# Window attention of an eight-stage network: the subtraction on GpSimd, one exponential per slot, row sums from a column of ones

**Profile.** How to read it: one execution, slowest core, us unless ns; L and a number is a source line. 1 busy time by engine, 2 the same in 40 slices (tenths; PEclk the granted TensorE clock), 3 DMA queues, 4 the chain that set the end, 5 groups by cost and what they waited for, 6 DMA issues and landing times.

```text
span 1122.9 us, 43294 instructions
## 1 busy us (share of the span) xinstructions
PE 1055.2 (94%) x16362; PEld 748.7 (67%) x16362; DVE 871.3 (78%) x3183; ACT 693.7 (62%) x2459; POOL 632.7 (56%) x953
## 2 busy tenths in 40 slices
PE   6988978999999998999999999899999998899997
PEld 3436854555555546777777778688888887566765
DVE  5983668999999987889998998566667777667673
ACT  0124859999999974666666666544446665455453
POOL 6312458888888873466666666433333333465655
PEclk9996999999999999999999999999999999899999
DMA  7000000000000000000000000000000000000000
GB/s 259 1 1 1 2 2 2 0 0 0 0 0 0 0 2 2 4 0 0 0 0 0 0 0 2 2 2 2 2 2 2 2 3 1 2 12 21 12 22 20
DMA packets 11033, 10.81 MB, mean 10 GB/s; under 512 B 9392, under 2 KB 10032, under 8 KB 10800
## 3 DMA queue, kind: packets, MB, share of 16 engines
q1 hardware_dynamic: 10928, 9.35, 2.8%
HBM read 7.25 MB, written 2.10 MB: 8 GB/s over the span
## 4 chain that ended last, share of the span: by engine, by line
PE 58%; ACT 19%; DVE 11%; issue 7%; POOL 2%; DMA 0%; SPq 0%; ACTq 0%; DVEq 0%; POOLq 0%
ACT big L791 15%; PE bank L1581 10%; PE bank L1936 6%; PE bank L1955 5%; PE bank L1576 5%; DVE big L1356 3%; PE bank L159 3%; PE bank L1203 2%; PE bank L1224 2%; PE bank L1244 2%; DVE big L1392 2%; PE bank L1566 2%; PE bank L1563 2%; PE bank L1234 2%; PE bank L1195 2%
## 5 line engine op out<-in xcount | busy, mean ns | idle before, releaser
L791 ACT ACTIVATE big<-big 128x128 f32<-128x128 f32 x512 | 211.8, 553 | 2.6 <-DVE big L844 2.5
L791 ACT ACTIVATION_READ_ACCUMULATOR big<-big 128x1 f32 x512 | 164.6, 352 | 0.0
L620 POOL TENSOR_TENSOR big<-big 128x512 f32<-128x512 f32 x128 | 132.9, 1041 | 44.1 <-DVE big L833 42.9
L844 DVE CUSTOM_DVE_ANT_0 big<-bank,cst 128x128 f32<-128x128 f32 x512 | 117.9, 286 | 3.1 <-issue 2.9
L1673 POOL TENSOR_TENSOR big<-g_a,g_b 64x64 f32<-64x64 f32 x128 | 46.0, 360 | 131.5 <-DVE g_a L1660 131.5
L1075 POOL TENSOR_TENSOR big<-big 128x512 f32<-128x512 f32 x64 | 66.7, 1043 | 93.9 <-DVE big L1372 93.9
L738 PEld LDWEIGHTS bank<-cst,big 128*128 128x128 f32 x512 | 55.7, 141 | 63.7 <-POOL big L620 23.9
L1651 DVE TENSOR_TENSOR_SCAN g_t<-g_zero_r,bank 128x128 f32<-128x128 f32 x128 | 53.8, 420 | 50.6 <-ACT g_zero_r L1623 49.9
L2000 ACT ACTIVATE big<-bank 128x512 f32<-128x512 f32 x128 | 66.1, 602 | 41.7 <-PE bank L1936 41.7
L738 PE MATMUL bank<-cst,big 128*128 128x128 f32 x512 | 82.4, 283 | 6.8 <-POOL big L620 4.1
L1955 PEld LDWEIGHTS bank<-cst,big 128*64 128x64 f32 x2048 | 63.2, 138 | 18.2 <-issue 17.4
(11 more groups left out here) (283 smaller groups left out, 3038.5 us busy)
## 6 DMA issues: line engine op xcount, KB each, us to landing
cst<-consts_dram SPq DMA_DIRECT2D x1, 3364.5 KB, 14.0
out_dram<-h SPq DMA_DIRECT2D x8, 256.0 KB, 2.6
big<-x_dram SPq DMA_DIRECT2D x3, 512.0 KB, 5.7
cst<-consts_dram SPq DMA_DIRECT2D x3, 256.0 KB
big<-x_dram SPq DMA_DIRECT2D x1, 513.0 KB, 4.0
big<-consts_dram SPq DMA_DIRECT2D x4, 96.0 KB, 2.2
cst<-consts_dram SPq DMA_DIRECT2D x4, 48.0 KB, 1.9
g_ih_exchanged<-consts_dram SPq DMA_DIRECT2D x2, 96.0 KB, 5.8
```

Source lines behind the costliest of these rows:

```text
L620: nc.gpsimd.tensor_tensor(P, P, a_rs[t % 4].unsqueeze(2).to_broadcast([128, 4, 128]), ALU.mult).then_inc(a_n_r, 1)
L791: m = nc.scalar.activation(P, P, ACT.Exp, bias=a_mx[tb % 4][:, k:k + 1], scale=-1.0, accum_out=a_sm[tb % 4][:, k:k + 1])
L844: m = nc.vector.tensor_tensor_reduce(a_P[t % 4][:, 128 * k:128 * (k + 1)], scores_bank(t)[:, 128 * k:128 * (k + 1)], c("a_bias", 512 * (u ...
```

**Starting point.**

- time, median of 3 runs (lowest to highest): 1125.75 us (1123.65 to 1126.19)
- profiled execution: time, span: 1124.79 us, 1122.9 us
- busy over the span: PE, PEld: 94%, 67%
- busy over the span: DVE, ACT, POOL: 78%, 62%, 56%
- granted TensorE clock, mean of the span: 0.978
- exponentials of the windowed attention (L791), first of the costliest groups: 512, 211.8 us busy
- reads of their sums (L791): 512, 164.6 us busy
- a 128x512 exponential of a later stage (L1306), mean of one: 632 ns

**Task.**

```python
def _L0_attn_ref(x, qkv_weight, qkv_bias, proj_weight, proj_bias, bias_table):
    ...
    q, k, v = (qkv[0], qkv[1], qkv[2])
    scale = hd ** (-0.5)
    attn = jnp.einsum('whqd,whkd->whqk', q * scale, k)
    coords = jnp.arange(WINDOW)
    rel_idx = coords[:, None] - coords[None, :] + WINDOW - 1
    rpb = bias_table[rel_idx]
    attn = attn + jnp.transpose(rpb, (2, 0, 1))[None]
    ...
    attn = jax.nn.softmax(attn, axis=-1)
    out = jnp.einsum('whqk,whkd->wqhd', attn, v).reshape(Bb * nW, WINDOW, C)
    out = out @ proj_weight.T + proj_bias
...
    h = h + _L0_attn_ref(_layernorm(h, axis=-1), L0_attn_qkv_weight, ...)
```

**Change tried.** GpSimd no longer scales probabilities; it subtracts the minima, and ScalarE then takes one exponential over the whole slot, without sums. The padded values get a column of ones, so that the row sums come out of the product with the values. The head outputs of a lane are transposed to token-major (four transposes), VectorE inverts the sums there and scales, one more transpose turns the scaled outputs back, and one matmul with the plain weights projects them, in place of 8 matmuls with padded weights. ScalarE copies every transposed slot out of PSUM, where VectorE had copied every other one. VectorE adds the bias of the keys and masks them in one instruction, which GpSimd had masked. The product that nothing reads is gone; the transposes of the head outputs stand in that bank. The residual of a lane comes one lane later, and the layer norm of the last four sequences moves into the next stage.

```diff
     def stage1b_dve(v):
+        def blank_values(l):
+            heads = a_v[l].rearrange("p (h d) -> p h d", d=32)
+            nc.vector.memset(heads[:, :, 9:32], 0.0).then_inc(a_setup, 1)
+            nc.vector.memset(heads[:, :, 8:9], 1.0).then_inc(a_setup, 1)
...
-        def spread(i, l):
-            pool.wait_ge(a_k_r, i * 2 + (l + 1))
-            if l or exists(i, -1):
-                pool.wait_ge(a_sc_r, i * 8 + 4 * l)
-            nc.gpsimd.tensor_tensor(a_kz[l].rearrange("p (h k) -> p h k", h=4), a_k[l].unsqueeze(1).to_broadcast([128, 4, 128]),
-                                    a_m4[:, :].unsqueeze(2).to_broadcast([128, 4, 128]), ALU.mult).then_inc(a_kz_r, 1)
-        def normed(i, t):
-            pool.wait_ge(a_rs_r, i * 8 + (t + 1))
+        def shifted(i, t):
+            pool.wait_ge(a_mx_r, i * 8 + (t + 1))
             P = a_P[t % 4].rearrange("p (j k) -> p j k", j=4)
-            nc.gpsimd.tensor_tensor(P, P, a_rs[t % 4].unsqueeze(2).to_broadcast([128, 4, 128]), ALU.mult).then_inc(a_n_r, 1)
+            nc.gpsimd.tensor_tensor(P, P, a_mx[t % 4].unsqueeze(2).to_broadcast([128, 4, 128]), ALU.subtract).then_inc(a_sub_r, 1)
...
-            ib, tb = back(i, t, 2)
+            ib, tb = back(i, t, 1)
             if exists(ib, 0):
-                normed(ib, tb)
-            if u == 2 and exists(i, l, N2 - 1):
-                spread(i + l, 1 - l)
+                shifted(ib, tb)
             if u == 3 and exists(i, 1):
...
-        def unread(i, l):
-            pe.wait_ge(a_mx_r, i * 8 + (4 * l + 1))
-            nc.tensor.matmul(scores_bank(0), eye, c("a_bias", 0, 512), start=True, stop=True)
+        def heads_out(i, l):
+            pe.wait_ge(a_oT_r, i * 2 + (l + 1))
+            if not i_is(i, N2):
+                pe.wait_ge(a_mx_r, i * 8 + (4 * l + 1))
+            for u in range(4):
+                m = nc.tensor.transpose(heads_bank(i, l)[:, 128 * u:128 * u + 128], a_oT[l][:, 128 * u:128 * u + 128], eye)
+            m.then_inc(a_ob_r, 1)
...
+        def heads_normedT(i, l):
+            pe.wait_ge(a_on_r, i * 2 + (l - 1))
+            if exists(i, l, N2 - 1):
+                pe.wait_ge(a_kz_r, i * 2 + (l + 2))
+            if lane_back(i, l, 3):
+                pe.wait_ge(a_h_r, i * 2 + (l + 2))
+            nc.tensor.transpose(bank(3)[:, 256:384], a_on[l], eye).then_inc(a_ont_r, 1)
...
         def attended(i, t):
             l, u = t // 4, t % 4
-            if u % 2:
-                pe.wait_ge(a_pta_r, i * 4 + (t // 2 + 1))
-            else:
-                pe.wait_ge(a_ptd_r, i * 4 + (t // 2 + 1))
+            pe.wait_ge(a_pta_r, i * 8 + (t + 1))
...
@@ -707,16 +722,10 @@
         def project(i, l):
-            pe.wait_ge(a_oT_r, i * 2 + (l + 1))
+            pe.wait_ge(a_onT_r, i * 2 + (l - 2))
             pe.wait_ge(a_h_r, i * 2 + (l + 1))
-            for s in range(2):
-                for g in range(2):
-                    for half in (0, 64):
-                        m = nc.tensor.matmul(bank(3)[half:half + 64, 128 + 64 * s:192 + 64 * s],
-                                             a_oT[l][:, 128 * (2 * s + g) + half:128 * (2 * s + g) + half + 64], a_pp[:, 64 * g:64 * g + 64],
-                                             start=(g == 0), stop=(g == 1))
-            m.then_inc(a_pr_r, 1)
+            nc.tensor.matmul(bank(3)[:, 128:256], a_onT[parity(l, 1)], c("a_p"), start=True, stop=True).then_inc(a_pr_r, 1)
...
-            if u == 3 and exists(i, 0):
-                unread(i, l)
             ib, tb = back(i, t, 3)
             if exists(ib, 0):
-                pe.wait_ge(a_n_r, ib * 8 + (tb + 1))
-                if tb % 2:
-                    pe.wait_ge(a_ptd_r, ib * 4 + (tb // 2 + 1))
-                elif tb or exists(ib, -1):
-                    pe.wait_ge(a_pta_r, ib * 4 + tb // 2)
+                pe.wait_ge(a_e_r, ib * 8 + (tb + 1))
+                if tb or exists(ib, -1):
+                    pe.wait_ge(a_pta_r, ib * 8 + tb)
                 for k in range(4):
                     m = nc.tensor.transpose(bank(4)[:, 128 * k:128 * (k + 1)], a_P[tb % 4][:, 128 * k:128 * (k + 1)], eye)
                 m.then_inc(a_pt_r, 1)
+            if u == 3 and not i_is(i, N2) and lane_back(i, l, 2):
+                heads_normedT(i, l)
             ib, tb = back(i, t, 4)
             if u and exists(ib, 0):
                 attended(ib, tb)
             if u == 1 and exists(i, l, N2 - 1):
                 qkv(i + l, 1 - l)
+            if u == 1 and not (i_is(i, N2) and l) and lane_back(i, l, 2):
+                heads_out(i, l)
...
                     rows(i + l, 1 - l)
-                if isinstance(i, int) and i == N2 and l:
-                    setup7_pe(pe, 1)
-                if exists(i, -1, N2 - 1):
+                if lane_back(i, l, 3):
                     project(i, l)
                 if exists(ib, 0):
                     attended(ib, tb)
...
-            ib, tb = back(i, t, 1)
+            ib, tb = back(i, t, 2)
             if exists(ib, 0):
-                act.wait_ge(a_mx_r, ib * 8 + (tb + 1))
-                for k in range(4):
-                    P = a_P[tb % 4][:, 128 * k:128 * (k + 1)]
-                    m = nc.scalar.activation(P, P, ACT.Exp, bias=a_mx[tb % 4][:, k:k + 1], scale=-1.0, accum_out=a_sm[tb % 4][:, k:k + 1])
-                m.then_inc(a_e_r, 1)
+                act.wait_ge(a_sub_r, ib * 8 + (tb + 1))
+                nc.scalar.activation(a_P[tb % 4], a_P[tb % 4], ACT.Exp, scale=-1.0).then_inc(a_e_r, 1)
             ib, tb = back(i, t, 3)
-            if tb % 2 and exists(ib, 0):
+            if exists(ib, 0):
                 act.wait_ge(a_pt_r, ib * 8 + (tb + 1))
                 nc.scalar.copy(a_PT[tb % 4], bank(4)).then_inc(a_pta_r, 1)
...
+            if u == (1 if i_is(i, N2) and l else 3) and lane_back(i, l, 2):
+                act.wait_ge(a_ont_r, i * 2 + (l - 1))
+                nc.scalar.copy(a_onT[l], bank(3)[:, 256:384]).then_inc(a_onT_r, 1)
...
-            if t == 6 and exists(i, -1):
-                square(act, i + LN[1], i * 4 - 4, 4, 0)
+            if t == 4 and exists(i, -2):
+                square(act, i + (LN[1] - 1), i * 4 - 8, 4, 0)
...
-        def keys(i, l):
+        def spread(i, l):
             v.wait_ge(a_qkv_r, i * 2 + (l + 1))
-            nc.vector.tensor_scalar(a_k[l], bank(3)[:, 0:128], c("a_bk"), None, ALU.add).then_inc(a_k_r, 1)
+            nc.vector.scalar_tensor_tensor(a_kz[l].rearrange("p (h k) -> p h k", h=4), bank(3)[:, 0:128].unsqueeze(1).to_broadcast([128, 4, 128]),
+                                           c("a_bk"), a_m4[:, :].unsqueeze(2).to_broadcast([128, 4, 128]), ALU.add, ALU.mult).then_inc(a_kz_r, 1)
+        def residual(i, l):
+            v.wait_ge(a_pr_r, i * 2 + (l - 2))
+            hp = h[:, bass.ds(i * 4 + (2 * l - 6), 2), :]
+            nc.vector.tensor_tensor(hp, hp, bank(3)[:, 128:256].rearrange("p (b c) -> p b c", c=C), ALU.add).then_inc(a_h_r, 1)
+        def normed(i, l):
+            ob = heads_bank(i, l).rearrange("p (h d) -> p h d", d=32)
+            v.wait_ge(a_ob_r, i * 2 + (l - 1))
+            nc.vector.reciprocal(a_rs[l], ob[:, :, 8]).then_inc(a_rs_r, 1)
+            if lane_back(i, l, 4):
+                v.wait_ge(a_ont_r, i * 2 + (l - 3))
+            v.wait_ge(a_rs_r, i * 2 + (l - 1))
+            nc.vector.tensor_tensor(a_on[l].rearrange("p (h d) -> p h d", d=8), ob[:, :, 0:8], a_rs[l].unsqueeze(2).to_broadcast([128, 16, 8]),
+                                    ALU.mult).then_inc(a_on_r, 1)
...
             l, u = t // 4, t % 4
-            ib, tb = back(i, t, 2)
-            if exists(ib, 0):
-                v.wait_ge(a_e_r, ib * 8 + (tb + 1))
-                nc.vector.reciprocal(a_rs[tb % 4], a_sm[tb % 4]).then_inc(a_rs_r, 1)
+            if u == 1 and lane_back(i, l, 3):
+                residual(i, l)
...
-            if u == 1 and exists(i, -1, N2 - 1):
-                v.wait_ge(a_pr_r, i * 2 + (l - 1))
-                hp = h[:, bass.ds(i * 4 + (2 * l - 4), 2), :]
-                nc.vector.tensor_tensor(hp, hp, bank(3)[:, 128:256].rearrange("p (b c) -> p b c", c=C), ALU.add).then_inc(a_h_r, 1)
-            ib, tb = back(i, t, 3)
-            if tb % 2 == 0 and exists(ib, 0):
-                v.wait_ge(a_pt_r, ib * 8 + (tb + 1))
-                if tb >= 4 or exists(ib, -1):
-                    v.wait_ge(a_av_r, ib * 8 + (tb - 3))
-                nc.vector.tensor_copy(a_PT[tb % 4], bank(4)).then_inc(a_ptd_r, 1)
+            if u == 2 and exists(i, l, N2 - 1):
+                spread(i + l, 1 - l)
+            if u == (0 if i_is(i, N2) and l else 2) and lane_back(i, l, 2):
+                normed(i, l)
             if u == 3:
                 ij, lj = (i, 0) if l else (i - 1, 1)
                 if exists(ij, 0):
                     v.wait_ge(a_av_r, ij * 8 + (4 * lj + 4))
                     if exists(ij, -1):
-                        v.wait_ge(a_pr_r, ij * 2 + (lj - 1))
+                        v.wait_ge(a_ob_r, ij * 2 + (lj - 1))
```

(118 more changed lines are left out.)

**After the run.** Change in run time: -1.3%.

| | before | after |
|---|---|---|
| time, median (lowest to highest) | 1124.87 us, 4 runs (1123.65 to 1126.19) | 1109.6 us, 4 runs (1108.08 to 1113.5) |
| ratio to before, 95% interval | | 0.9874, [0.9858, 0.9891] |
| profiled execution: time, span | 1124.79 us, 1122.9 us | 1108.08 us, 1106.1 us |
| a lane, mean of six in the steady part | 7.69 us | 7.30 us |

The kernel is faster by 1.3%, 14 to 15 us. The length of a lane is read from the starts of its scores on TensorE, over an even number of lanes because every second one carries a layer norm: (310.49 - 264.32) / 6 before, (300.83 - 257.01) / 6 after. With 32 lanes the difference of 0.39 us is 12.5 us.

What follows compares the result with a forecast made beforehand. ScalarE was taken to bound the kernel before, with TensorE close behind. A lane of 7.5 or 7.4 us against 7.64 saves about 8 us over 32 lanes, tail and layer norm cancelling: 1117 us, range 1095 to 1135.

Steps and rivals of the forecast that it cites:

- ScalarE sets the pace: Windowed attention before the change: ScalarE, busy all 50.00 of 50 us, bounds; the change takes about half its work away.
- TensorE is close behind: Windowed attention after the change: ScalarE no longer bounds, but TensorE keeps part of that from being gained.
- The sum of 7.5 us a lane: Windowed attention: larger of TensorE's work and bank loop per slot, 1.6 + 2.2 + 1.6 + 2.1, against 7.64 us before.
- the loop of the bank that the transposes go through: Single bank of the transposes: transposes, copy, next transposes take at least about 1.6 us a slot.
- The fourth slot: Last slot of a windowed-attention lane: TensorE's own work, with the next scores, estimated at 2.1 us.
- The 8 us that were forecast: Windowed attention: about 0.25 us saved per lane times 32 lanes.
- The tail and the move of the last layer norm: End of the pipeline: the longer tail costs some 2 us, moving the last layer norm gives as much back.
- The way to the other side: Second and third slots: new TensorE-VectorE crossings stall both, lane 7.9 us, kernel about 1135 us; chance of slower 0.31.

**Why the prediction was right in its direction and wrong in its reason.**

**The measured outcome.** The change takes the kernel from 1124.87 to 1109.6 us (ratio 0.9874, 0.9858 to 0.9891), because a lane of the windowed attention falls from 7.69 to 7.30 us. The main cause is that several limits at nearly the same place were removed at once: ScalarE's full queue, VectorE's work in the lanes with a layer norm, and a loop from lane to lane, which is the largest part. The loop ran from the scores through the fixed order of VectorE, or in every second lane of TensorE, to the bias of the next lane's keys and the reciprocals, then through GpSimd's scaling of a slot to its mask of the keys, and the next scores started 0.24 us after the mask ended. After the change VectorE masks the keys straight out of PSUM (0.75 us), 2.44 and 1.76 us ahead of the scores in the two kinds of lanes, and GpSimd, which now subtracts the minima, no longer stands between the keys and the scores. Of the kernel before, a version with one exponential per slot, VectorE's copies of the transposed slots cut to a quarter and no unread product took 1119.45 us with a lane of 7.52 us; with GpSimd's mask cut as well, from 1.04 to 0.40 us, it took 1110.9 us with a lane of 7.27 us. These reliefs together give nearly what the change gives, and the mask, taken away last, is some 8 us of it.

**"ScalarE sets the pace", since it is busy for all 50.00 of 50 us, failed.** The kernel before with one exponential per slot instead of four had ScalarE busy for 29.64 of 50 us and ran at a ratio of 0.9994 (0.9976 to 1.0013). ScalarE was one of several limits at nearly the same place. With the exponentials and VectorE's copies cut together the lane fell to 7.52 us, a ratio of 0.9951; leaving out TensorE's unread product as well gave no more. Only when GpSimd's mask was cut too did the lane fall to 7.27 us, a ratio of 0.9892. The prediction had named the mask among the work that GpSimd loses and given it no part in the pace. That a gain came as forecast is therefore luck in part: the work taken from ScalarE, from which the gain was worked out, gives nothing by itself, and the same change happened to remove the other limits. Cutting the mask alone, without the other reliefs, was not tried, nor was putting the mask back on GpSimd in the kernel after; that the loop held the kernel before, and not only the relieved one, is read from its trace.

The Trainium skill ("Perfetto Trace Analysis", section "Identifying the Most-Contended Engine") says that the most-contended engine is the one with the highest occupancy and is to be optimized first. Here the measurement differs: the engine that was busy 50.00 of 50 us was relieved of 41% of that and the time stayed. The Trainium skill ("Perfetto Trace Analysis", section "Optimization Strategy") advises to look at the gaps of the engine that one optimizes and to ask which semaphore each waits for. In this trace the gap that leads to the loop is on another engine than the busiest: GpSimd's idle 1.97 us ahead of its scaling, released by VectorE's reciprocal.

**"TensorE is close behind" held, and VectorE stood there too.** In the kernel after, putting the unread product back gave a lane of 7.78 us and a ratio of 1.0003 to the kernel before, though in part by a wait for VectorE that the product brings with it; letting VectorE take every other copy again gave 7.71 us and 0.9994. Each gives back the whole gain. The parts of the change can therefore not be priced one by one: relief of one engine shows nothing until the others are relieved, and lack of one undoes all.

**The sum of 7.5 us a lane had the right form in every second lane, and its terms were mis-sized.** For each slot it took the larger of TensorE's work and the loop of the bank that the transposes go through, 1.6 + 2.2 + 1.6 + 2.1. The trace after shows transposes starting at 281.11, 283.16, 284.61, 287.29 and 288.69 us: 2.05 in the second slot, 1.45 in the third, 2.68 in a fourth slot of a lane with a layer norm, and 1.40 in a first. In the lane behind it the fourth slot takes 2.13 us (292.19 to 294.32), so that this lane is 7.03 us. The loop's term was 1.6 and measured 1.40 to 1.45: the copy that it counted was VectorE's, of 0.68 us, and ScalarE's took 0.59, and the next transposes started 0.11 us after it in place of 0.19. The fourth slot was taken as TensorE's work, which holds where there is no layer norm; with one it is VectorE's, since the scores wait there for the minima. The errors leave a mean of 7.30 us. Against 7.69 that is 32 times 0.39, 12.5 us. The 8 us that were forecast belong to a lane of 7.4 us; the sum's own 7.5 against 7.64 gives 0.14 a lane, 4.5 us.

**The tail and the move of the last layer norm, forecast to cancel, cost 1.3 us.** From the last minima to the first reciprocal of the next stage it was 420.0 - 409.4 = 10.6 us before and 405.7 - 393.8 = 11.9 us after. The gain itself lies between the first minima of the windowed attention and the last: 409.4 - 162.8 = 246.6 us before and 393.8 - 162.0 = 231.8 us after, 14.8 us less. The first four lanes, in which the pipeline fills, gain more than the steady ones: from the first scores to the fifth lane's it was 195.50 - 161.51 = 34.0 us before and 190.90 - 160.75 = 30.1 us after. The next stage, from that reciprocal to the GRU's first scan, took 305.2 us before and 302.7 after, which cannot be put down to the change: in two kernels that gain nothing, the kernel before without the unread product and with one exponential per slot, it took 302.2 and 306.8 us.

**The way to the other side did not come.** The head outputs' way out to VectorE, scaled there, and back in was to stall TensorE and VectorE and make the lane 7.9 us. VectorE's inversion and scaling of a lane's outputs, 0.25 and 0.29 us, stand in its order ahead of minima for which the scores wait in every second lane, but the second and third slots, where the stall was feared, took 2.05 and 1.45 us.

**What to carry to other kernels.**

In a pipeline of engines with fixed orders, look for the loop from one round to the next before counting busy time: start at an instruction that begins each round and follow what released it, through queue order as well as semaphores, until you are back at it one round earlier. An engine that is busy all the time may merely stand at the same place as the loop; relieve it alone in a trial before building on it. Where several limits lie within a few per cent, a change has to relieve them all, and undoing any one part afterwards shows only that it was needed.

**What the runs showed of the hardware that was not expected.**

Four 128x128 exponentials with sums cost ScalarE far more than one 128x512 exponential without, though the elements are as many. From 250 to 314 us of the kernel before, 134 of the first kind (536 ns each) and 135 reads of their sums (335 ns each) stood on a ScalarE that was never idle; the single one took 632 ns in the kernel after. With a single one in the kernel before ScalarE's busy time from 250 to 300 us fell from 50.00 to 29.64 us, for the same lane to 0.04 us. There the shift was still taken from a column, and the single one took 723 ns.

A mean duration on a full engine is too long to carry over. The same 128x512 copy out of PSUM had a mean of 709 ns on ScalarE in the kernel before, where rows of its instructions overlap, and of 587 ns in the kernel before with one exponential per slot, where ScalarE has gaps.

The granted TensorE clock stayed at 1.00 (the level of 2.4 GHz) from 250 to 300 us in every kernel, also without the unread product, when TensorE was busy for 42.88 of 50 us.
